# Splitting the transposition of the attention values over two steps

## What was changed

The job `turn_values` stands in step 3, which had no side job. Its first two transpositions, of the first column group, are issued at the end of step 2; the other two, and the signal to VectorE, come as the side job of step 3. VectorE's reading of the turned values goes to step 3 with it, behind that step's maximum. `turn_maxima`, which was issued between the scores and the values of step 4, is issued behind the values. In the lead-in, `weight8` moves from step 3 to step 2 of batch 1.

```diff
-EVEN = {0: ("k0", 4), 1: ("out", -2), 2: ("turn_values", -1), 4: ("turn_maxima", 1), 5: ("turn_heads", -1),
+EVEN = {0: ("k0", 4), 1: ("out", -2), 3: ("turn_values", -1), 4: ("turn_maxima", 1), 5: ("turn_heads", -1),
         6: ("k1", 4), 7: ("v0", 2)}
-ODD = {0: ("v1", 1), 1: ("out", -2), 2: ("turn_values", -1), 4: ("turn_maxima", 1), 5: ("turn_heads", -1),
+ODD = {0: ("v1", 1), 1: ("out", -2), 3: ("turn_values", -1), 4: ("turn_maxima", 1), 5: ("turn_heads", -1),
        6: ("q0", 5), 7: ("q1", 5)}
...
-              (1, 1): ("largest_x", 0), (1, 3): ("weight8", 0), (BATCH, 0): ("out", BATCH - 2), (BATCH, 1): (None, 0)}
+              (1, 1): ("largest_x", 0), (1, 2): ("weight8", 0), (BATCH, 0): ("out", BATCH - 2), (BATCH, 1): (None, 0)}
...
+            def turn_half(g):
+                for half in range(2):
+                    to = (2 * half + g) * P
+                    ins = nc.tensor.transpose(ps_side[:, to:to + P],
+                                              valuesT[:, g * SEQ + half * P:g * SEQ + (half + 1) * P], ident)
+                return ins
+
+            def turn_first_half(it, k, s):
+
+                name, ahead = job(it, k, s)
+                j = k + ahead
+                if not exists(it, j):
+                    return
+                if due(count := side(name, it, j) - 1):
+                    pe.wait_ge(side_read, count)
+                pe.wait_ge(values_copied, batch(it, j) + 1)
+                turn_half(0)
+
...
                 elif name == "turn_values":
-                    pe.wait_ge(values_copied, batch(it, j) + 1)
-                    for g in range(2):
-                        for half in range(2):
-                            to = (2 * half + g) * P
-                            ins = nc.tensor.transpose(ps_side[:, to:to + P],
-                                                      valuesT[:, g * SEQ + half * P:g * SEQ + (half + 1) * P], ident)
+                    ins = turn_half(1)
...
                     scores(it, k, s)
-                    early = job(it, k, s)[0] == "turn_maxima"
-                    if early:
-                        side_job(it, k, s)
                     sum_values(it, k, s)
-                    if not early:
-                        side_job(it, k, s)
+                    side_job(it, k, s)
+                    if s < 7 and job(it, k, s + 1)[0] == "turn_values":
+                        turn_first_half(it, k, s + 1)
```

## The program it belongs to

```python
xn = layernorm(x)
q = rope(xn @ Wq.T + bq); k = rope(xn @ Wk.T + bk); v = xn @ Wv.T + bv    # 16 heads of 8
attn = softmax(q @ k.T / sqrt(8)) @ v           # for each batch and head
return x + (attn @ Wo.T + bo) + ffn_fp8(xn, W_ffn, b_ffn)
```

## The kernel as it stood

| | before |
|---|---|
| time of the runs | 452.32 us (450.2 to 455.06) |
| profiled execution: time / span | 450.38 / 448.6 us |
| mean granted TensorE clock | 0.971 |
| TensorE busy | 411.5 us (92%) |
| VectorE busy | 397.9 us (89%) |
| ScalarE busy | 374.9 us (84%) |
| GpSimd busy | 314.6 us (70%) |

### Profiler output for the unedited kernel

The page is one execution under the profiler, slowest core; times in us unless marked ns, Lnnn a source line. Parts: engine busy times, 40 slices in busy tenths (PEclk is TensorE's granted clock), DMA queues, the critical chain, the costliest instruction groups (busy, mean ns, idle before and its releaser), DMA issues.

```text
span 448.6 us, 15134 instructions
## 1 busy us (share of the span) xinstructions
PE 411.5 (92%) x5006; PEld 173.5 (39%) x5006; DVE 397.9 (89%) x634; ACT 374.9 (84%) x813; POOL 314.6 (70%) x405
## 2 busy tenths in 40 slices
PE   3686898999999999999999999999999999999994
PEld 1243343343434343434344343434343434344332
DVE  4999989999999999999999999999999999999532
ACT  3788578998888889888988888888898989889881
POOL 5799784777877777777777788877777777732442
PEclk9997589999999999999999999999999999999997
DMA  7960421324142424223241424142424124130000
GB/s 206 288 194 6 143 82 59 112 71 143 49 133 75 142 71 134 71 92 105 73 134 64 141 69 119 59 141 71 141 71 132 58 86 129 55 104 14 10 18 23
DMA packets 69177, 43.60 MB, mean 97 GB/s; under 512 B 3731, under 2 KB 65686, under 8 KB 69142
## 3 DMA queue, kind: packets, MB, share of 16 engines
q1 hardware_dynamic: 68614, 42.88, 31.4%
q10 hardware_dynamic: 528, 0.26, 0.2%
HBM read 21.89 MB, written 17.30 MB: 87 GB/s over the span
## 4 chain that ended last, share of the span: by engine, by line
PE 74%; ACT 8%; DVE 7%; issue 5%; DMA 3%; SPq 2%; ACTq 0%
PE ps_values L1087 27%; PE ps_cols L1056 22%; PE ps_side L1112 7%; ACT probs L660 6%; PE ps_side L1117 4%; PE ps_side L1129 4%; PE ps_side L1157 4%; DVE maxima L895 3%; PE ps_side L1151 3%; DMA xg<-in_L_attn_x 2%; PE ps_side L1122 1%; DVE largest L799 1%; DVE stats L764 1%; PE ps_rows L1030 1%; PE ps_side L1160 1%
## 5 line engine op out<-in xcount | busy, mean ns | idle before, releaser
L895 DVE TENSOR_REDUCE maxima<-ps_rows 128x4 f16<-128x1024 f32 x256 | 304.8, 1225 | 17.2 <-PE ps_rows L1030 16.6
L660 ACT ACTIVATE probs<-ps_cols 128x512 f32<-128x512 f32 x512 | 277.8, 597 | 29.0 <-PE ps_cols L1056 23.2
L1087 PE MATMUL ps_values<-probs,v_pad 128*32 128x256 f32 x2048 | 166.7, 393 | 2.2 <-ACT valuesT L707 1.1
L1056 PE MATMUL ps_cols<-q_stack,k_stack 32*128 32x256 f16 x1024 | 131.9, 275 | 8.6 <-ACT probs L660 1.5
L1030 PE MATMUL ps_rows<-k_stack,q_stack 32*128 32x256 f16 x1024 | 130.5, 279 | 2.9 <-DVE maxima L895 2.9
L1056 PEld LDWEIGHTS ps_cols<-q_stack,k_stack 32*128 32x128 f16 x1024 | 44.4, 92 | 96.4 <-ACT probs L660 52.9
L568 POOL TENSOR_SCALAR x_magic<-x_magic 128x256 f32<-128x256 f32 x32 | 12.9, 405 | 72.8 <-issue 36.9
L1087 PEld LDWEIGHTS ps_values<-probs,v_pad 128*32 128x32 f32 x2048 | 43.0, 108 | 51.4 <-issue 50.7
L1030 PEld LDWEIGHTS ps_rows<-k_stack,q_stack 32*128 32x128 f16 x1024 | 43.2, 93 | 7.2 <-DVE maxima L895 4.7
L515 POOL TENSOR_TENSOR turned<-turned,table 128x512 f32<-128x512 f32 x32 | 40.7, 1271 | 6.9 <-ACT turned L678 6.6
L678 ACT ACTIVATE turned<-ps_side,bias_cols 128x256 f32<-128x256 f32 x64 | 30.2, 472 | 15.8 <-PE ps_side L1112 14.7
(11 more groups left out here) (103 smaller groups left out, 435.0 us busy)
## 6 DMA issues: line engine op xcount, KB each, us to landing
q_stack<-scratch_q SPq DMA_DIRECT2D x32, 256.0 KB, 3.3
k_stack<-scratch_k SPq DMA_DIRECT2D x32, 256.0 KB, 3.9
scratch_q<-parts SPq DMA_DIRECT2D x16, 256.0 KB, 2.5
scratch_k<-parts SPq DMA_DIRECT2D x16, 256.0 KB, 2.5
out<-result SPq DMA_DIRECT2D x32, 128.0 KB, 1.8
xc<-xnT SPq DMA_DIRECT2D x14, 256.0 KB, 2.4
scratch_q<-parts SPq DMA_DIRECT2D x16, 128.0 KB, 2.2
scratch_k<-parts SPq DMA_DIRECT2D x16, 128.0 KB, 2.2
```

Of the source, the lines that this page charges most:

```text
L660: nc.scalar.activation(probs[:, h % 8, :], ps_cols[:, h % 2, :], ACT.Exp, scale=SCALE)\
L895: v.tensor_reduce(to, ps_rows[u % 2][:], AX.X, ALU.max, negate=True).then_inc(rows_reduced, 1)
L1056: ins = mm(ps_cols[:, j, kt * SEQ:(kt + 1) * SEQ], k_stack[rows, buf, t, kt * P:(kt + 1) * P], q_stack[rows, buf, t, :], start=True, stop= ...
L1087: ins = mm(ps_values[32 * j:32 * j + 32, g * SEQ:(g + 1) * SEQ], v_pad[:, buf, kt, h, :], probs[:, h % 8, kt * SEQ:(kt + 1) * SEQ], start= ...
```

## Forecast, written ahead of the run

TensorE was taken to set the pace (busy 92%), VectorE close behind (89%). The hoped-for 9 us was not expected; a later step 5, 31 x 0.16 or 5 us on 452.3, gave 457 us, range 448 to 462.

## On the chip

New time over old: 1.0163, so slower.

The kernel after took 456.92 us (median of 4 runs, 456.54 to 460.8) beside 451.45 us for the kernel before (median of 4 runs, 450.2 to 455.06): a ratio of 1.0163, with a 95% interval of 1.0127 to 1.0198. It is slower by 1.6%. The profiled execution has a span of 455.4 us against 448.6 us; the mean granted clock was 0.978 against 0.971, so the clock is not the reason.

The account below looks back on a forecast made before the run.

Parts of the forecast that it names:

- the two transpositions moved into step 3 would bring nothing: TensorE, steps 2 and 3: step 2 shorter by 0.29 us, some 9 us over 32, not expected to show.
- ScalarE's exponentials, started earlier, would wait for the later step 4: ScalarE, steps 3 and 4: four exponentials, back to back for 2.16 us before, would end about where they did.
- the scaling would end 1.15 us later: VectorE: behind one more maximum, scaling ends near 218.57 instead of 217.42; the turn of the maxima must wait for it.
- ScalarE's copy of the turned maxima and the exponentials of step 5 would slip: ScalarE, into step 5: both may slip by as much as the scores of step 5, or more; about 0.16 us.
- The size of the loss: Start of step 5's scores: 218.85 instead of 218.69, about 0.16 us a batch, 5 us over 31.
- Three terms of the sum: Scaling ends near 218.57, turn of the maxima starts near 218.68, scores of step 5 go out at about 218.85.
- half a block of transpositions takes half its time: TensorE, step 2: half of a 0.66 us block issuing in about 0.59 leaves, making step 2 shorter by 0.29 us.
- The case for a faster kernel: VectorE's gaps before the maxima of steps 0 and 1 let it run ahead: 447 us; faster by over 1%: chance 0.2.

## Review

### Why the prediction was right

The main cause of the slowdown, 456.92 us against 451.45 (ratio 1.0163), is the new place of VectorE's scaling of the values. A batch goes through eight steps, with one row maximum on VectorE in each. The scaling now stands behind the maximum of step 3, and the turn of the maxima (their transposition on TensorE in step 4), which uses the same PSUM bank, waits for it: 6.9 us in 28 waits, where the kernel before had none. With only that order on VectorE changed (and the maxima turned behind the values), and no transposition moved, the kernel took 459.58 us beside 450.12; with the maxima turned behind the values alone, 450.8 us. With the maximum of step 3 taken over half of the keys in the kernel after, the wait was gone and the kernel took 451.27 us. The splitting itself costs less: about 0.14 us a batch in steps 2 and 3, of which step 4, where TensorE waits less for ScalarE, gives 0.11 back.

The prediction was 457 us, slower by about 1%. That the measured time came within 0.1 us of it is luck in part. The forecast set 5 us on a base of 452.32 us (three runs), where 5.5 us on 451.45 us (four runs) were measured; and the loss in one batch was forecast too small. Point by point, with times in us from one and the same batch in the traces of the two kernels:

- That the two transpositions moved into step 3 would bring nothing: held. From a step's scores to the next, step 2 fell from 1.61 to 1.39 us, and step 3 rose from 1.07 to 1.43.
- That ScalarE's exponentials, started earlier, would wait for the later step 4 and end about where they did: held, but for 0.13 us. Before they ran as four in a row for 2.16 us, now as two pairs, with 0.35 us of idle time before the second that ended with the scores of step 4. Against the scores of step 2, the four ended at 4.19 us before (218.74 - 214.55) and at 4.32 us after (222.39 - 218.07).
- That the scaling would end 1.15 us later, and the turn of the maxima wait for it: held. After the scores of step 2 the scaling ended at 2.87 us before (217.42 - 214.55) and at 4.05 after (222.12 - 218.07), 1.18 us later. The turn was forecast to start at 4.13 (218.68 - 214.55), and started at 4.19 (222.26 - 218.07). Put behind one more maximum, the reading of the values waited for the whole of it. The Trainium skill (PSUM — Partial Sum Buffer, "Engine vs sequencer instructions") calls VectorE's queue strict FIFO; the trace agrees, as the reciprocal of the kernel after stands behind two maxima, from 218.91 to 221.33, and starts only at 221.23, as the second of them ends. In this kernel the next writer of the shared bank waits until the last reader has counted up `side_read`, and the wait of 0.28 us at 222.26 is that wait. The Trainium skill (PSUM — Partial Sum Buffer, "PSUM bank collisions raise a hardware error") asks for such a guard by bank and quadrant rather than by address; no run here leaves the guard out.
- That ScalarE's copy of the turned maxima and the exponentials of step 5 would slip by as much as step 5's scores or more: held. After the scores of step 2 the copy began at 4.50 us (222.57 - 218.07) instead of 4.09 (218.64 - 214.55), and the exponentials at 4.82 (222.89 - 218.07) instead of 4.56 (219.11 - 214.55).
- The size of the loss was too small, and that is the step that missed: 0.16 us a batch was forecast for the start of step 5, and 0.25 us is what the two traces show (4.39 against 4.14 us from the scores of step 2 to those of step 5). Three terms of the sum were each 0.03 us too small. The scaling ended at 4.05 us after the scores of step 2 and not at 4.02 (218.57 - 214.55): the maximum of step 3 could not start where it was assumed to, and the two maxima took 2.42 us together, where the pair behind them took 2.35, as the second head's scores in step 3 still waited for ScalarE. The turn of the maxima started 0.14 us behind the scaling, not 0.11, and the next scores 0.20 us behind the turn, not 0.17.
- The forecast that half a block of transpositions takes half its time missed as well, without bearing on the sum. From the start of a block to the next scores a block of four took 0.59 us (216.16 - 215.57); two blocks of two took 0.37 us each (219.46 - 219.09 and 220.89 - 220.52), 0.15 us more together.
- The case for a faster kernel, 447 us with half of 9 us kept, would not have come even without the wait: with the maximum of step 3 halved and the wait gone, the kernel after took 451.27 us, 1.0036 times that of before (1.0009 to 1.0062). Steps 2 to 4 then take 4.17 us against 4.14. Without a wait the turn was forecast to start 3.70 us after the scores of step 2 (218.25 - 214.55); it started at 3.96 (217.45 - 213.49), so the wait costs 0.23 us a batch and not 0.43. Step 4, freed of its wait for ScalarE, gave 0.11 us back, and the two short blocks took it again.

### What to carry to other kernels

When a producer's job moves by a step, its reader on another engine moves too, and in an in-order queue it passes behind whole instructions: here two transpositions of 0.37 us, moved on TensorE, put a maximum of 1.2 us on VectorE in front of the release of a shared bank. Before filling an empty slot, follow the job to the next user of its buffer, and see how much slack the reader had. And price the parts of a split job from a row of that size: here two groups of two took 0.15 us more than one of four.

### What the runs showed that was not expected

VectorE was busy for 89% of the span in the kernel before, yet 0.5 us less of its work in each batch, with the maximum of step 3 taken over half of the keys, changed nothing (449.32 us against 450.12, ratio 0.9988, 0.9969 to 1.0007). The same cut in the kernel after was worth most of its loss (1.0163 down to 1.0036). What this work of VectorE was worth depended on its place, not on the engine's busy share.
